# A transformer front end on one core: ones as filler, first stack shared by two engines, second stack projected

**Profiler page.** How to read it: one execution, slowest core, us unless ns; L and a number is a source line. 1 busy time by engine, 2 the same in 40 slices (tenths; PEclk the granted TensorE clock), 3 DMA queues, 4 the chain that set the end, 5 groups by cost and what they waited for, 6 DMA issues and landing times. The chain is left out here.

```text
span 685.2 us, 12676 instructions
## 1 busy us (share of the span) xinstructions
PE 658.5 (96%) x4444; PEld 312.5 (46%) x4444; DVE 438.1 (64%) x1088; ACT 412.1 (60%) x779; POOL 440.9 (64%) x496
## 2 busy tenths in 40 slices
PE   7799798999999999999999999999999999999996
PEld 5443344445344544444444453444444454444443
DVE  6677869586666667576766767576666767566300
ACT  2235455566667666666667656766667556666662
POOL 4810457976678567866778666875666566567554
PEclk9858999999999999999999999999999999999999
DMA  4390633342536333353545524363434523332320
GB/s 133 124 283 26 135 92 98 99 147 66 139 98 215 95 98 95 71 190 94 139 98 178 132 50 113 77 215 94 125 97 116 177 64 100 77 94 63 92 63 17
DMA packets 52544, 76.76 MB, mean 112 GB/s; under 512 B 6017, under 2 KB 19201, under 8 KB 52481
## 3 DMA queue, kind: packets, MB, share of 16 engines
q1 hardware_dynamic: 52480, 75.95, 40.3%
HBM read 56.66 MB, written 18.87 MB: 110 GB/s over the span
## 5 line engine op out<-in xcount | busy, mean ns | idle before, releaser
L747 DVE TENSOR_REDUCE nmax<-sc 128x1 f32<-128x512 f32 x512 | 329.2, 685 | 191.2 <-PE sc L894 188.8
L548 ACT ACTIVATE probs<-st 128x512 f32<-128x512 f32 x512 | 277.8, 595 | 54.2 <-PE st L912 53.9
L449 POOL TENSOR_TENSOR gated<-gate_at,relu 128x512 f32<-128x512 f32 x128 | 163.5, 1277 | 183.9 <-ACT relu L553 146.7
L453 POOL TENSOR_TENSOR g<-gated,relu 128x512 f32<-128x512 f32 x128 | 162.9, 1273 | 33.0 <-PE acc L939 15.3
L553 ACT ACTIVATE relu<-upb 128x512 f32<-128x512 f32 x128 | 76.4, 597 | 143.3 <-PE upb L982 143.3
L912 PE MATMUL st<-stacks 32*128 32x512 f32 x512 | 151.5, 578 | 0.0
L939 PE MATMUL acc<-dn,g 128*128 128x128 f32 x1024 | 148.4, 289 | 2.1 <-POOL g L453 2.1
L939 PEld LDWEIGHTS acc<-dn,g 128*128 128x128 f32 x1024 | 124.5, 192 | 44.7 <-issue 40.4
L894 PE MATMUL sc<-stacks 32*128 32x512 f32 x512 | 138.2, 503 | 6.1 <-DVE nmax L747 5.8
L933 PE MATMUL pv<-probs,v_aug 128*32 128x512 f32 x1024 | 138.1, 612 | 0.0
L982 PE MATMUL upb<-xnT,up 128*128 128x512 f32 x256 | 133.4, 603 | 1.0 <-DVE att_y L758 0.7
(11 more groups left out here) (131 smaller groups left out, 436.6 us busy)
## 6 DMA issues: line engine op xcount, KB each, us to landing
gate_at<-gate_rows SPq DMA_DIRECT2D x64, 512.0 KB, 6.5
stacks<-q_stack SPq DMA_DIRECT2D x31, 256.0 KB, 4.7
stacks<-k_stack SPq DMA_DIRECT2D x31, 256.0 KB, 5.2
q_stack<-qk_parts SPq DMA_DIRECT2D x28, 256.0 KB, 6.4
k_stack<-qk_parts SPq DMA_DIRECT2D x28, 256.0 KB, 5.6
x_res<-in_x SPq DMA_DIRECT2D x8, 256.0 KB, 7.0
out<-y SPq DMA_DIRECT2D x8, 256.0 KB, 6.9
m_rows<-m_parts SPq DMA_DIRECT2D x96, 4.0 KB
```

The source lines that it names most:

```text
L449: nc.gpsimd.tensor_tensor(gated[:, u % 2, :], gate_at[:, group % RING, u % GATES, :], relu[:, u % RELUS, :], ALU.mult).then_inc(gated_read ...
L453: nc.gpsimd.tensor_tensor(g[:, u % 2, :], gated[:, u % 2, :], relu[:, u % RELUS, :], ALU.mult).then_inc(g_ready, 1)
L548: nc.scalar.activation(probs[:, u % 2, h, :], st_b[h % 2][:], ACT.Exp).then_inc(probs_ready, 1)
L747: nc.vector.tensor_reduce(out=nmax[:, s % 2, at:at + 1], in_=sc_b[tile % SC_BANKS][:], op=ALU.max, axis=AXX, negate=True).then_inc(s_read, 1)
```

**Old kernel.**

| | us |
|---|---|
| median of three runs | 691.18 (690.74 to 691.9) |
| the profiled execution | 687.3, span 685.2 |
| TensorE busy | 658.5 (96%) |
| VectorE / ScalarE / GpSimd busy | 438.1 / 412.1 / 440.9 |

**Computes.**

```python
xn = layernorm(x)
q, k, v = rope(xn @ Wq.T), rope(xn @ Wk.T), xn @ Wv.T          # per head
att = softmax(q @ k.T / sqrt(8)) @ v
s = sigmoid(xn @ gate_w.T); choose 4 groups, then 6 experts by s + e_bias
w = 2.5 * s[chosen] / sum(s[chosen])
moe = sum_e w[e] * relu(xn @ up[e].T)**2 @ down[e].T
shared = relu(xn @ sup.T)**2 @ sdown.T
out = x + att + moe + shared
```

**Modification.**

- `warm` multiplies a tile of ones, set by VectorE, by itself, where it transposed the identity; it no longer needs the identity's load. The counts and places change: 15, 3, 2, and 3 after each score ahead that has no other work behind it.
- The first batch's transposed rows are evacuated in halves by ScalarE and VectorE, from two banks. Transposes start with each normalised tile.
- First stack: ScalarE writes a sign-mixed high part, VectorE adds the rest, k first, q in two pieces. Second stack: projected too, parts by ScalarE, sum by GpSimd; its four copies through DRAM go.
- The first batch's shared products, q and k, use banks of their own; the routing of the first two batches uses the Sigmoid function, whose table is loaded early.
- Six scores of the next step are ahead in place of four, and the first eight units take at most five in place of six in four units.
- Loads of weights come in another order; the gate transposition and the third batch's products move by a unit or so; one cut moves to GpSimd.

```diff
-FIRST_AHEAD = 4
+FIRST_AHEAD = 6
...
-        if u < TT:
-            left = min(left, QUAD + 2)
+        if u < 2 * TT:
+            left = min(left, QUAD + 1)
...
-        V1_UNIT, GATE0_UNIT = 1, 3
+        V1_UNIT, GATE0_UNIT, X2_UNIT, Q2_UNIT = 0, 4, 1, 3
...
-        WARM_FIRST, WARM_COPY, WARM_CHAIN = 30, 6, 10
-        BESIDE = (("v", 0), ("shared", 0), ("shared", 1), ("x", 1), ("q", 1), ("k", 1), ("logits", 1))
-        NW1, NW2, NUP, NALL = 4, 3, 5, 7
+        ROUTE0_MID, ROUTE0_END = {0: 2, 1: 4, 2: 6, 3: 8}, {0: 3, 1: 5, 2: 7}
+        SIGMOIDS = 2
+        WARM_FIRST, WARM_COPY, WARM_CUT, WARM_AHEAD = 15, 3, 2, 3
+        BESIDE = (("q", 0), ("k", 0), ("rows", 1), ("rows", 0), ("v", 0), ("shared", 0), ("shared", 1), ("x", 1), ("q", 1))
+        BEHIND = {1: ("k", 1), 2: ("logits", 1)}
+        NW1, NW2, NUP, NDN = 4, 3, 2, 2
+        XN_HALF = T // 2
...
-            for dst, src in ((wq, wqT), (wk, wkT), (fac, rope), (gate, gateT)):
+            for dst, src in ((wk, wkT), (wq, wqT), (fac, rope), (gate, gateT)):
                 sp.dma_start(dst[:], src).then_inc(w_ld, 16)
             load_x(1)
+            load_x(2)
             for dst, src in ((wv, wvT), (sup, shared_upT)):
                 sp.dma_start(dst[:], src).then_inc(w2_ld, 16)
             sp.dma_start(ebias[:], e_bias.partition_broadcast(P)).then_inc(w2_ld, 16)
-            load_x(2)
             for half_at in (slice(0, NE * EI // 2), slice(NE * EI // 2, NE * EI)):
-                sp.dma_start(up[:, half_at], upT[:, half_at]).then_inc(w2_ld, 16)
-            store_rows(0, 0, slice(QUAD, 2 * QUAD), stored_1)
-            store_rows(0, 1, slice(QUAD, 2 * QUAD), stored_1)
-            store_rows(0, 0, slice(2 * QUAD, H), stored_2)
-            load_stack(0, 1)
-            store_rows(0, 1, slice(2 * QUAD, H), stored_2)
+                sp.dma_start(up[:, half_at], upT[:, half_at]).then_inc(up_ld, 16)
+            for w in range(2):
+                store_rows(0, w, slice(2 * QUAD, H), stored_2)
             load_max(0)
             load_stack(0, 2)
             load_stack(0, 3)
-            sp.dma_start(sdn[:], shared_down.rearrange("(n p) d -> p n d", p=P)).then_inc(w2_ld, 16)
-            sp.dma_start(dn[:], down.rearrange("(n p) d -> p n d", p=P)).then_inc(w2_ld, 16)
+            sp.dma_start(sdn[:], shared_down.rearrange("(n p) d -> p n d", p=P)).then_inc(dn_ld, 16)
+            sp.dma_start(dn[:], down.rearrange("(n p) d -> p n d", p=P)).then_inc(dn_ld, 16)
...
+            def second_stack(w):
+                pool.wait_ge(rows_high, 4 if w else 6)
+                rows = stacks[:, 1, w, :]
+                nc.gpsimd.tensor_tensor(rows, low_part[:, w, :], rows.bitcast(F32), ALU.add).then_inc(stack_1, 1)
...
-            replicate(0)
-            replicate(1)
-            pool.wait_ge(xn_first, 1)
+            for j in range(2):
+                for w in (1, 0):
+                    replicate(j, w)
             set_v(0)
             pool.wait_ge(half_ready, 1)
-            inverse_std((1, 2), 0)
+            inverse_std((1,), 0)
+            normalise(1, range(TT))
             for k in range(4):
                 split(0, k)
-            normalise(1, range(TT))
+            second_stack(1)
+            second_stack(0)
             for i in range(NSH):
                 square(0, i)
+            set_v(1)
+            inverse_std((2,), LN_STEPS)
             normalise(2, range(TT))
-            set_v(1)
             for k in range(4):
                 split(1, k)
+            cut_max(pool, nc.gpsimd, 1)
...
+                n = XN_HALF if i == 0 else T
                 act.wait_ge(xnT_psum, i + 1)
-                nc.scalar.activation(xnT[:, i * T:(i + 1) * T], up_b[:], ACT.Copy).then_inc(xnT_ready, 1)
+                nc.scalar.activation(xnT[:, i * T:i * T + n], up_b[:, 0:n], ACT.Copy).then_inc(xnT_ready, 1)
+            def stack_high(j, w):
+                act.wait_ge(rows_psum, 2 * j + 2 - w)
+                act.wait_ge(low_ready, 1)
+                src = (pv_b, acc_b)[w]
+                nc.scalar.activation(stacks[:, j, w, :], src[:], ACT.Copy, scale=sign_fac[:, w:w + 1]).then_inc(rows_high, 1)
+                if j:
+                    nc.scalar.activation(low_part[:, w, :], src[:], ACT.Copy, scale=low_fac[:, w:w + 1]
+                                         ).then_inc(rows_high, 1)
...
+            def first_turned():
+                dve.wait_ge(xnT_psum, 1)
+                nc.vector.tensor_copy(xnT[:, XN_HALF:T], st_b[0][:, XN_HALF:T]).then_inc(xnT_half, 1)
+            def first_stack(w, columns):
+                dve.wait_ge(rows_high, 2 - w)
+                src, rows = (pv_b, acc_b)[w][:, columns], stacks[:, 0, w, columns]
+                nc.vector.scalar_tensor_tensor(rows, src, low_fac[:, w:w + 1], rows.bitcast(F32), ALU.mult, ALU.add
                                                ).then_inc(stack_set, 1)
...
+            low_factors()
+            first_turned()
+            stats_of(1)
+            moments(1).then_inc(var_ready, 1)
+            first_stack(1, slice(0, T))
+            first_stack(0, slice(0, P))
+            first_stack(0, slice(P, T))
             for i in range(TILES):
                 row_max(i)
+            nc.vector.tensor_copy(ident_b[:], ident[:]).then_inc(ident_ready, 1)
             cut_max(dve, nc.vector, 0)
+            route(0, 0)
             for i in range(FIRST_AHEAD):
-                if i < ROUTE0_FIRST:
-                    route(0, i)
                 row_max(TILES + i)
+            stats_of(2)
+            moments(2).then_inc(var_ready, 1)
+            route(0, 1)
...
-            def project_rows(w):
-                pe.wait_ge(rows_ready, w + 1)
-                nc.tensor.matmul((pv_b, acc_b)[w][:], w_rows[:, w, :], xnT[:, 0:T], start=True, stop=True
+            def project_rows(j, w):
+                pe.wait_ge(rows_ready, 2 * j + 2 - w)
+                if j:
+                    pe.wait_ge(stack_set, 1 if w else 3)
+                nc.tensor.matmul((pv_b, acc_b)[w][:], w_rows[:, j, w, :], xnT[:, 0:T], start=True, stop=True
                                  ).then_inc(rows_psum, 1)
             def warm(n, to):
                 for _ in range(n):
-                    nc.tensor.transpose(to[:, 0:P], ident[:], ident[:])
+                    nc.tensor.matmul(to[:, 0:P], blank[:], blank[:], start=True, stop=True)
...
+            pe.wait_ge(blank_ready, 1)
+            warm(WARM_FIRST, sc_b[0])
             pe.wait_ge(id_ld, 16)
-            warm(WARM_FIRST, sc_b[0])
             transpose_x(0)
             warm(WARM_COPY, sc_b[0])
             pe.wait_ge(w_ld, NW1 * 16)
+            pe.wait_ge(xnT_half, 1)
             pe.wait_ge(xnT_ready, 1)
-            project_rows(0)
-            project_rows(1)
-            project(0, 0)
-            project(0, 1)
+            project_rows(0, 1)
+            project_rows(0, 0)
             logits(0)
             for i in range(TILES // 2):
                 score(2 * i)
                 score(2 * i + 1)
-                for kind, k in BESIDE[i:i + 1]:
-                    beside(kind, k)
-            pe.wait_ge(exp_ready, 2)
+                beside(*BESIDE[i])
+            beside(*BESIDE[TILES // 2])
+            pe.wait_ge(sh_relu, NSH)
+            warm(WARM_CUT, st_b[0])
+            pe.wait_ge(xnT_ready, 2)
             max_transpose(0)
-            pe.wait_ge(qk32_ready, 4)
-            warm(WARM_CHAIN, acc_b)
             for i in range(FIRST_AHEAD):
                 score(TILES + i)
-            warm(WARM_CHAIN, acc_b)
-            pe.wait_ge(m_ready, 1)
+                if i in BEHIND:
+                    beside(*BEHIND[i])
+                else:
+                    warm(WARM_AHEAD, st_b[0])
+            pe.wait_ge(sig_ready, 2)
+            pe.wait_ge(qk32_ready, 4)
...
```

More of the change, by code:

```diff
@@ L114, in build @@
         fac = sb("fac", [P, 2 * B])
-        w_rows = sb("w_rows", [P, 2, P]); low_fac = sb("low_fac", [P, 2]); low_row = sb("low_row", [P, 2])
-        ident = sb("ident", [P, P])
+        w_rows = sb("w_rows", [P, 2, 2, P]); low_fac = sb("low_fac", [P, 2]); low_row = sb("low_row", [P, 2])
+        sign_fac = sb("sign_fac", [P, 2]); low_part = sb("low_part", [P, 2, T])
+        ident = sb("ident", [P, P]); blank = sb("blank", [P, P]); blank_out = sb("blank_out", [P, 1])
         gate_at = sb("gate_at", [P, RING, GATES, T])
@@ L162, in build @@
         x_ld = [sem(f"x_ld{i}") for i in range(B)]
[L163 removed]
+        id_ld = sem("id_ld"); w_ld = sem("w_ld"); w2_ld = sem("w2_ld")
+        up_ld = sem("up_ld"); dn_ld = sem("dn_ld"); x_res_ld = sem("x_res_ld")
         st_ld = [sem(f"st_ld{j}") for j in range(NQ)]
@@ L503, in turned_out @@
             def turned_out(i):
+                n = XN_HALF if i == 0 else T
                 act.wait_ge(xnT_psum, i + 1)
-                nc.scalar.activation(xnT[:, i * T:(i + 1) * T], up_b[:], ACT.Copy).then_inc(xnT_ready, 1)
```

(109 more changed lines are left out.)

36 lines of the change are left out of this document (16 added, 20 removed).

**Outcome.** Change in run time: -1.6%.

The changed kernel took 679.79 us (679.25 to 681.75) beside 690.96 us of the kernel before (690.5 to 691.9): ratio 0.9842, interval 0.9819 to 0.9865, so 11.2 us less. The profiled pair shows less of it: 679.25 against 687.3 us, spans 677.5 against 685.2 us, since the profiled execution of before was one of its quicker ones.

A forecast was written before the change was run, and what follows sets the result against it. Up to about 80 us a chain from normalisation through row maxima and their DMA to nearly always busy TensorE units bounds the kernel; 1.4 + 2 + 5.5 = 9 us saved, so 682 us predicted, range 674 to 690.

The forecast's parts named there:

- TensorE is busy throughout behind the front, so what it saves reaches the end: Behind about 80 us: TensorE is always busy, so time saved in the front reaches the kernel's end; no separate size.
- First score 1.4 us sooner, by a first stack that VectorE shares with ScalarE: First stacks: shared with ScalarE, q side cut so its first quarter suffices, scores start about 1.4 us sooner.
- no table load ahead of V: Between the projections and V: the sigmoid table no longer loads there; no size given.
- With fewer fillers another 2 us at the first unit: Before the first unit: fewer fillers and a second stack without a copy through DRAM save another 2 us, an estimate.
- Clock 5.5 us, half of the 11.5 missing: From 38 to 100 us: 11.5 us of clock missing; filler during row maxima and cut keeps half, 5.5 us.
- products at full clock soon wait for VectorE's maxima: Behind the front: why only half the missing clock is gained, as full-clock products soon wait for VectorE; no separate size.
- The gates must come earlier too: First down products need the gates, for which GpSimd waits 36.8 us; transposition moved to unit 4 is still earlier.
- The other side: ScalarE and GpSimd work delays scores ahead or SyncE's queue: clock falls, loop starts 2 us later, 693 us.

**Why the prediction was right, and where it was off.**

**The outcome's main cause.** 690.96 us became 679.79, and two parts add up to it. The larger is the shorter front: with the 14 filler products behind the first stack's row maxima taken out of the changed kernel, it took 684.77 us beside 690.98 of the kernel before (ratio 0.9913, interval 0.987 to 0.9957), at nearly the same mean clock (0.970 and 0.966). The first unit then began at 32.3 us in place of 38.2. The smaller is the filler: with it the changed kernel took 682.38 us on the same chip (ratio 0.9884, 0.9837 to 0.9931). It lifts the mean clock from 0.970 to 0.985 but delays the first unit to about 36.4 us. The intervals of these two ratios overlap, so the net 2.4 us of the filler is the likeliest size and not settled; the clock's rise is clearer (0.978 to 0.986 with it, 0.959 to 0.985 without).

What makes the front shorter is shown in part. Up to the last row maximum the changed kernel led by 4.4 us, and neither kernel had run a filler behind its maxima by then: that part is due to the rearranged work and to the shorter first filler. The rest of the 5.9 us at the first unit is not separated, since the kernel before has 20 filler transpositions there, 2.40 and 2.39 us, the second ten ending just where its first unit begins, and it was never run without them.

Single executions at equal clock, from several chips, show what each part is worth:

| mean clock | before | change | change without the 14 fillers | change, identity filler |
|---|---|---|---|---|
| 0.983 to 0.986 | 683.9 | 680.7 to 683.1 | 677.1, 678.1 | |
| 0.970 to 0.971 | 687.5 to 690.7 | | 684.5 to 685.3 | 686.8 to 687.4 |

The clock matters by about 6 us from 0.970 to 0.983 in the kernel before. At 0.983 the changed kernel took 682.9 and 683.1 us, only 1 us less than the kernel before (683.9, twice); without the 14 fillers it is 5 to 6 us quicker than the kernel before at equal clock. So what the filler gives is the higher clock, and it takes 3 to 5 us for it.

**"TensorE is busy throughout behind the front, so what it saves reaches the end": mostly right.** From the eleventh unit to the last the lead stays at 7.6 to 7.7 us. But it had been 10.3 us at the sixth.

**First score 1.4 us sooner, by a first stack that VectorE shares with ScalarE: that part right, another one missed.** From the first projection to the first score it took 3.1 us in place of 4.4, so 1.3 us came from there. The first score came 2.3 us sooner in all (13.28 against 15.62 us), since the projection itself began 1.0 us sooner. The forecast had no term for that. In the kernel before, the first filler, 30 transpositions, kept TensorE from rows that had been ready for 2.1 us; with ones in place of the identity in that kernel, this filler lasted 3.0 us longer and the first score came 3.2 us later. From the first row maximum to the last it then took 11.7 us in place of 13.8, another 2.1 us that the forecast names a reason for (no table load ahead of V) but no price: 1.28 us of it fits that load, for which the product with V waited before.

**"With fewer fillers another 2 us at the first unit": the step that failed.** The first unit came 1.8 us sooner in all, where 1.4 + 2 was forecast, though the lead was 4.4 us at the last row maximum. There are fewer filler products, 14 in place of 20 behind the maxima, but each of ones is two matrix instructions, 0.31 us at full clock, so they last 4.4 us where the 20 had lasted 4.8; without them the first unit starts at 32.17 us. The cut of the maxima also grew, and the lead fell from 4.4 to 2.8 us there: one of its casts took 1.79 us beside a GpSimd memset that now falls there, against 0.17 before.

**Clock 5.5 us, half of the 11.5 missing: right in sum, wrong in course.** The clock stayed at 1.00 from 30 to 70 us, and from the first unit to the sixth the lead grew by 8.5 us, up to VectorE's limit (busy 4.83 of 5 us from 40 to 50 us); 2.6 us were given back later, at half clock behind the idle stretches at 68 and 95 us. So 5.9 us net. That "products at full clock soon wait for VectorE's maxima" was right. The Trainium skill, "TensorE: Matmul & The Clock Gate", section "What's actually happening", says that the default state is throttled and that activity releases it; the runs agree in direction: the filler of ones gave 0.985, none gave 0.970, but the shorter filler of identities, 0.55 us for three, no more than none, 0.969. The traces also show a start at 1.00 and falls at different times for the same instructions.

**"The gates must come earlier too": right, but not early enough.** They came 5.0 us sooner (turned at 58.38, before 63.39 us), while the seventh unit was reached about 10 us sooner. So TensorE waited 3.46 us for the first gated rows and ran at half clock from 71 to 77 us. The kernel before had idled as long in this unit, 1.78 and 1.70 us, but for VectorE; 1.1 us of the lead went there. 14 fillers in that wait gave 677.93 and 678.12 us at 0.994 in two executions, 690.55 and 735.29 us in the other two: open.

**The other side, a loop that starts later because the second stack or SyncE's queue is late: didn't occur.** The scores ahead were not held up by the second stack, and the maxima's DMA of the second step cost TensorE no wait above 0.8 us.

**The sum.** 1.8 + 8.5 - 2.6 = 7.7 us in the traces beside 1.4 + 2 + 5.5 = 9 forecast. The medians give 11.2, since the profiled execution of the kernel before ran at 0.975 while its executions elsewhere had a median of 0.966; where a typical execution lost the rest was not profiled. The forecast of 682 us came within 2.2 us of 679.79, and part of that is luck: the first unit fell 1.6 us short, and what the kernel before loses in a typical execution beyond the profiled one was not in the sum.

**What to carry to other kernels.**

Filler on TensorE has a price in its own time, and a product and a transposition aren't the same length: compare fillers by their microseconds in the trace, put them where nothing is waiting for TensorE, and time the kernel without them too. The first filler is no exception: look whether it is over when the first rows are ready. Where a front is sped up, follow the slowest side chain (here the gates) as well, or the gain turns into a new idle stretch. Where the clock varies between executions, judge by many executions with their clocks beside them, not by one pair of profiles.

**What the runs showed of the hardware that was not expected.**

The same instructions saw the clock fall at about 19 us in one execution and at 30 us in another, and one kernel took 683.9 to 697.9 us with a mean clock from 0.983 to 0.952.

What filler multiplies, ones or the identity, made no difference that could be seen once the lengths were alike: the median clock was 0.985 with both, on different chips and with two of six executions of the identity below 0.971.

A GpSimd memset of 1.80 us stretched VectorE's small casts from one SBUF tile to another. The changed kernel, and the same two casts in the kernel before:

```profile
25.46 1.90 DVE L830 CAST ident_b<-ident 128x128 bf16<-128x128 f32 x1
25.48 1.80 POOL L384 MEMSET v_aug<- 128x2048 f32 x1
...
25.59 1.79 DVE L259 CAST n_parts<-nmax 128x16 bf16<-128x16 f32 x1
```

```profile
12.12 0.20 DVE L782 CAST ident_b<-ident 128x128 bf16<-128x128 f32 x1
...
30.01 0.17 DVE L252 CAST n_parts<-nmax 128x16 bf16<-128x16 f32 x1
```

In the changed kernel all three end together, at 27.3 to 27.4 us; the second cast stands behind the first on VectorE. A memset of the same size meets VectorE at the start of the front too: from 5.91 to 7.72 us it holds up a small operation of the first normalisation, 1.72 us long (6.02 to 7.74) where its like took 0.17 in the kernel before, and TensorE waits 1.83 us for the rows behind it. The row maxima, which read a PSUM bank, took 2.72 us for four beside the same memset in the kernel before and 2.62 without it. The Trainium skill, "SBUF — State Buffer", section "SBUF: two separate sides", describes a pair of SBUF ports that VectorE and GpSimd share as "an exclusive lock, not a bandwidth split"; these rows agree with it. No run moved either memset away, so what that would give is open; both stand on the way to the first unit.
